# Second attention: ScalarE takes four of sixteen heads' exponentials straight from the scores; the token numbers, the statistics in the down projection and the order of the attention output are rewritten

### Which function is being tuned?

```python
# L0_ffn, its end: o is quantized, then the down projection; the residual is added
o = act_qdq(gate * up)
x = x + o @ lpbq_dequant(w_down).T
# L1_xattn: 16 heads of 16 features, 128 keys for each of 16 blocks
xn = _layernorm(x)
q, k, v = proj(xn, w_q, b_q), proj(ctx, w_k, b_k), proj(ctx, w_v, b_v)
scores = einsum('bhqd,bhkd->bhqk', q, k) / sqrt(16)
attn = softmax(scores, axis=-1)
out = einsum('bhqk,bhkd->bhqd', attn, v).transpose(0, 2, 1, 3).reshape(B, S, 256)
x = x + einsum('bsd,ed->bse', out, w_o) + b_o
# L1_ffn: 8 experts, the top 2 for each token, 2 groups of 8 blocks, capacity 160 per group and expert
router_probs = softmax(_layernorm(x) @ w_router)
gate, idx = top_k(router_probs, 2)
pos = cumsum(one_hot(idx), in token order, first choices first) - 1
expert_in = the rows whose pos < 160, for each expert          # 320 rows
h = relu(expert_in @ wi[e]);  expert_out = h @ wo[e]
x[row] += gate * expert_out
```

### Which lines change?

Four things. In the second attention VectorE's reduction gives the negated maximum, VectorE adds it to twelve heads only (8 and 4), and for the last four heads ScalarE takes the exponential straight from PSUM, one 128x128 activation per head with the maximum as bias; TensorE waits for these too before it overwrites the scores. The output scaling becomes one instruction instead of two, because the features keep the order of the heads and the rows of w_o are permuted as they are loaded (four DMAs of short runs, now ahead of the other three weights). In the down projection the statistics are split: variances at blocks 9 and 13, inverse roots one block later; GpSimd's first masked copy of the keys waits for the rounding of all 16 blocks instead of 8. In the routed layer the token numbers are made with the numbers as the stationary operand (32 columns) and SEL as the moving one (192 columns), 16 products in place of 32, copied to bf16 in SBUF, and turned and summed by four products with a column of two ones; they stand earlier in the expert before.

```diff
@@ -128,6 +128,7 @@
         ids = sb("ids", [P, 2 * NB + WIDE], BF16)
         pidx = sb("pidx", [P, 2], I32)
         par = sb("par", [P, 2])
+        pick = sb("pick", [P, 2], BF16)
         gb = sb("gb", [P, 2 * NH0])
         oscale = sb("oscale", [P, D])
@@ -249,7 +250,6 @@
         LG = XR[:, :, D:]
         r1 = sb("r1", [P, NB])
         gcol = sb("gcol", [P, 2, 3])
-        num = sb("num", [P, 2, 3])
         token = sb("token", [P, NE, 3], U32)
         OHs = XIT[:, 0:128].bitcast(BF16)
@@ -262,6 +262,8 @@
         segm = XIT[:, 1792:2048]
         LW = XIT[:, 2240:2368].rearrange("p (b e) -> p b e", b=NB)
         cidx_f = XIT[:, 2592:2592 + NG * SELW].rearrange("p (g c) -> p g c", g=NG)
+        digits = XIT[:, 3072:3456].bitcast(BF16).rearrange("p (u c) -> p u c", u=2)
         ids_f = XIT[:, 2560:2560 + 2 * NB].rearrange("p (b c) -> p b c", b=NB)
 
@@ -313,6 +315,8 @@
         BANK_OF = (1, 1, 0, 0)
+
+        VEC_HEADS = 12
         QUERY_BANK = ((2, 3), (6, 7), (4, 4), (4, 6))
         TURN_BANK = (4, 5, 4, 5, 4, 5, 6, 6)
 
@@ -351,7 +355,12 @@
             sp.dma_start(bk[:, :], A["L1_xattn_b_k"].rearrange("(k p) -> p k", p=P), allow_slow_non_contiguous=True).then_inc(s["late_in"], 16)
             sp.dma_start(bq[:, :], A["L1_xattn_b_q"].rearrange("(k p) -> p k", p=P), allow_slow_non_contiguous=True).then_inc(s["late_in"], 16)
             sp.dma_start(wrt[:, :, :], A["L1_ffn_w_router"].rearrange("(k p) e -> p k e", p=P)).then_inc(s["late_in"], 16)
-            for n, nme in ((1, "k"), (2, "v"), (0, "q"), (3, "o")):
+            for k in range(KD):
+                for e in range(2):
+                    sp.dma_start(LN[:, 3, k, :].rearrange("p (j e x) -> p j e x", j=4, e=2)[:, :, e],
+                                 A["L1_xattn_w_o"].rearrange("(k p) (e j x) -> k p e j x", p=P, e=2, j=4)[k, :, e]).then_inc(s["wo_in"], 16)
+            for n, nme in ((1, "k"), (2, "v"), (0, "q")):
                 sp.dma_start(LN[:, n], A[f"L1_xattn_w_{nme}"].rearrange("(k p) d -> p k d", p=P)).then_inc(s[f"w{nme}_in"], 16)
 
@@ -450,7 +459,7 @@
             def split_keys(b, u, h):
                 if isinstance(b, int) and b == 0:
-                    pool.wait_ge(s["oi_ready"], 8)
+                    pool.wait_ge(s["oi_ready"], NB)
                     pool.wait_ge(s["k_kept"], 8)
                 free_after(pool, s["scores"], b)
                 for r in range(2):
@@ -684,9 +693,18 @@
             q_out(0, 1)
             xt_copy(3)
+            def direct(b, u):
+                act.wait_ge(s["rm_ready"], b + 1)
+                if b >= 2:
+                    act.wait_ge(s["pt_tr"], 4 * (b - 2) + 4)
+                for h in range(VEC_HEADS, NH1):
+                    last = nc.scalar.activation(PR[:, u, h, :], pA[:, h // 4, (h % 4) * P:(h % 4 + 1) * P], ACT.Exp, bias=rm[:, u, h:h + 1])
+                last.then_inc(s["direct"], 1)
             def exps(b, u, e):
                 act.wait_ge(s["s_sub"], 2 * b + e + 1)
-                part = PR[:, u, e * NH1 // 2:(e + 1) * NH1 // 2, :]
+                part = PR[:, u, e * NH1 // 2:(NH1 // 2, VEC_HEADS)[e], :]
                 nc.scalar.activation(part, part, ACT.Exp).then_inc(s["p_ready"], 1)
             def os_copy(b, u):
@@ -732,6 +750,7 @@
                     pt_copy(y, y % 2, 1)
                     pt_copy(y, y % 2, 2)
                 if x < NB:
+                    direct(x, x % 2)
                     exps(x, x % 2, 0)
                 if 0 <= y < NB:
                     pt_copy(y, y % 2, 3)
@@ -819,7 +838,10 @@
             dve.wait_ge(s["consts"], 1)
             link(V_.tensor_scalar(pidx[:, 1:2], pidx[:, 0:1], 16, None, ALU.bitwise_and))
             V_.tensor_scalar(par[:, 0:1], pidx[:, 1:2], 0.0, None, ALU.is_equal)
-            V_.tensor_scalar(par[:, 1:2], pidx[:, 1:2], 0.0, None, ALU.is_gt)
+            link(V_.tensor_scalar(par[:, 1:2], pidx[:, 1:2], 0.0, None, ALU.is_gt))
+            link(V_.tensor_scalar(pidx[:, 1:2], pidx[:, 0:1], 31, None, ALU.bitwise_and))
+            V_.tensor_scalar(pick[:, 0:1], pidx[:, 1:2], 2.0, None, ALU.is_lt)
+            V_.tensor_scalar(pick[:, 1:2], pidx[:, 1:2], 2.0, None, ALU.is_lt)
             link(V_.tensor_copy(ident_b[:, :], ident[:, :]))
 
@@ -1121,10 +1143,14 @@
                     stats3(t - 2)
                 if t == 9:
                     dve.wait_ge(s["row_stats"], NB + 8)
-                    moments(3, 8, D)
+                    variances(8, D)
+                if t == 10:
+                    inverse_roots(3, 8)
                 if t == 13:
                     dve.wait_ge(s["row_stats"], NB + 12)
-                    moments(4, 4, D, None, 8)
+                    variances(4, D, None, 8)
+                if t == 14:
+                    inverse_roots(4, 4, None, 8)
                 if 10 <= t < NB:
                     norm3(t - 10)
             dve.wait_ge(s["row_stats"], 2 * NB)
@@ -1146,16 +1172,15 @@
                 V_.reciprocal(rs[:, u, :], o[:, :, DH1]).then_inc(s["rs_ready"], 1)
                 dve.wait_ge(s["rs_ready"], b + 1)
                 free_after(dve, s["a_tr"], b)
-                for e in range(2):
-                    last = V_.tensor_tensor(AO[:, u, :].rearrange("p (e j r d) -> p e j r d", e=2, j=4, r=2)[:, e], o.rearrange("p (j e r) d -> p e j r d", j=4, e=2)[:, e, :, :, 0:DH1],
-                                            rs[:, u, :].rearrange("p (j e r) -> p e j r", j=4, e=2)[:, e].unsqueeze(3).broadcast_to([P, 4, 2, DH1]), ALU.mult)
-                last.then_inc(s["ao_ready"], 1)
+                V_.tensor_tensor(AO[:, u, :].rearrange("p (h d) -> p h d", h=NH1), o[:, :, 0:DH1], rs[:, u, :].unsqueeze(2).broadcast_to([P, NH1, DH1]), ALU.mult).then_inc(s["ao_ready"], 1)
             sco = pA[:, :, :].rearrange("p j (k n) -> p (j k) n", n=P)
             def row_max(b, u):
                 dve.wait_ge(s["scores"], b + 1)
-                V_.tensor_reduce(rm[:, u, :], sco, AX.X, ALU.max).then_inc(s["rm_ready"], 1)
+                V_.tensor_reduce(rm[:, u, :], sco, AX.X, ALU.max, negate=True).then_inc(s["rm_ready"], 1)
             def less_max(b, u):
                 dve.wait_ge(s["rm_ready"], b + 1)
@@ -1163,8 +1188,8 @@
                     if b >= 2:
                         dve.wait_ge(s["pt_tr"], 4 * (b - 2) + 2 * e + 2)
-                    part = slice(e * NH1 // 2, (e + 1) * NH1 // 2)
-                    V_.tensor_tensor(PR[:, u, part], sco[:, part], rm[:, u, part].unsqueeze(2).broadcast_to([P, NH1 // 2, P]), ALU.subtract).then_inc(s["s_sub"], 1)
+                    part = slice(e * NH1 // 2, (NH1 // 2, VEC_HEADS)[e])
+                    V_.tensor_tensor(PR[:, u, part], sco[:, part], rm[:, u, part].unsqueeze(2).broadcast_to([P, part.stop - part.start, P]), ALU.add).then_inc(s["s_sub"], 1)
             for t in range(NB + 4):
                 if 0 <= t - 4 < NB:
                     stats4(t - 4)
@@ -1246,13 +1271,10 @@
             def number(e, u, h):
                 dve.wait_ge(s["id_done"], e + 1)
-                chunks = ((P, 0, 2), (ROWS - 2 * P, 2, 3))
-                for n, c, c1 in chunks:
-                    last = V_.tensor_reduce(num[0:n, u, c:c1], ps[7][0:n, 2 * c:2 * c1].rearrange("p (c i) -> p c i", i=2), AX.X, ALU.add)
-                last.then_inc(s["num_ready"], 1)
-                dve.wait_ge(s["num_ready"], e + 1)
-                for n, c, c1 in chunks:
-                    last = V_.tensor_scalar(token[0:n, cols(e, 1), c:c1].squeeze(1), num[0:n, u, c:c1], float(NB * S), None, ALU.add)
+                V_.tensor_copy(digits[:, u, :], ps[7][:, 0:NG * SELW]).then_inc(s["id_kept"], 1)
+                dve.wait_ge(s["id_sum"], e + 1)
+                for n, c, c1 in ((P, 0, 2), (ROWS - 2 * P, 2, 3)):
+                    last = V_.tensor_scalar(token[0:n, cols(e, 1), c:c1].squeeze(1), ps[7][0:n, NG * SELW + c:NG * SELW + c1], float(NB * S), None, ALU.add)
                 last.then_inc(s["token_ready"], 1)
             def gate_column(e, u, h):
@@ -1401,7 +1423,7 @@
                 if i >= 2:
                     pe.wait_ge(s["wtr_copied"], i - 1)
                 if n >= 9:
-                    pe.wait_ge(s[f"w{'qkvo'[n - 9]}_in"], 16)
+                    pe.wait_ge(s[f"w{'qkvo'[n - 9]}_in"], 64 if n == 12 else 16)
                 else:
                     pe.wait_ge(s["w_q"], NB if n >= 6 else 2 * NB // 3 + 1)
                 for k in range(2):
@@ -1538,6 +1560,7 @@
                 pe.wait_ge(s["km_ready"], b + 1)
                 if b >= 1:
                     pe.wait_ge(s["s_sub"], 2 * b)
+                    pe.wait_ge(s["direct"], b)
                 for e in range(2):
                     for j in range(4):
                         last = mm(ps[j][:, 2 * e * P:(2 * e + 2) * P], XITv[32 * j:32 * j + 32, e, b * P:(b + 1) * P],
@@ -1715,14 +1738,23 @@
                 u = e % 2
                 if e >= 1:
                     pe.wait_ge(s["token_ready"], e)
```

(26 more changed lines are left out.)

### What does the profiler show before the change?

How to read it: one execution, slowest core, us unless ns; L and a number is a source line. 1 busy time by engine, 2 the same in 40 slices (tenths; PEclk the granted TensorE clock), 3 DMA queues, 4 the chain that set the end, 5 groups by cost and what they waited for, 6 DMA issues and landing times.

```text
span 630.1 us, 9662 instructions
## 1 busy us (share of the span) xinstructions
PE 527.4 (84%) x3406; PEld 374.7 (59%) x3406; DVE 390.2 (62%) x953; ACT 290.5 (46%) x556; POOL 153.7 (24%) x218
## 2 busy tenths in 40 slices
PE   1869999899899500798999999987499999999994
PEld 1548866644344200687757677765377777777773
DVE  5766789754389978778699799966623321333011
ACT  1526667633499868200268788864021122112220
POOL 2715533000000000002032232202024544354531
PEclk9969999999899855799999999999699999999998
DMA  8800000000000000430000011004015453544410
GB/s 236 275 1 2 2 1 1 2 0 1 0 0 0 1 1 0 143 124 1 1 1 2 1 36 35 2 34 167 5 32 175 128 192 114 173 142 164 127 47 21
DMA packets 30154, 37.59 MB, mean 60 GB/s; under 512 B 6560, under 2 KB 25888, under 8 KB 30112
## 3 DMA queue, kind: packets, MB, share of 16 engines
q1 hardware_dynamic: 27040, 29.07, 14.1%
q0 software_dynamic: 3072, 7.95, 4.4%
HBM read 30.14 MB, written 6.88 MB: 59 GB/s over the span
## 4 chain that ended last, share of the span: by engine, by line
PE 56%; DVE 25%; ACT 7%; issue 7%; SPq 1%; DMA 1%; DVEq 0%; POOL 0%; POOLq 0%; ACTq 0%
PE pA L1748 11%; PE pB L1766 9%; PE pC L1511 6%; DVE rm L1158 5%; PE pA L1473 3%; ACT arena L577 2%; PE pC L1759 2%; PE pC L1385 2%; PE pC L1473 2%; PE pB L1473 2%; DVE arena L1078 2%; DVE arena L1167 2%; PE pC L1723 1%; PE pA L1366 1%; DVE am L1011 1%
## 5 line engine op out<-in xcount | busy, mean ns | idle before, releaser
L457 POOL TENSOR_TENSOR arena<-KT,par 128x256 f32<-128x256 f32 x32 | 19.6, 634 | 256.6 <-DVE arena L1098 178.5
L1748 PE MATMUL pA<-arena 128*128 128x320 f32 x256 | 72.2, 436 | 0.9 <-ACT arena L765 0.9
L772 ACT ACTIVATE arena<-pA 128x320 f32<-128x320 f32 x64 | 28.0, 437 | 73.7 <-PE pA L1748 65.3
L1748 PEld LDWEIGHTS pA<-arena 128*128 128x128 f32 x256 | 48.0, 190 | 19.5 <-ACT arena L765 1.0
L1766 PE MATMUL pB<-arena 128*128 128x256 f32 x256 | 59.3, 385 | 0.0
L1766 PEld LDWEIGHTS pB<-arena 128*128 128x128 f32 x256 | 47.4, 190 | 9.4 <-issue 3.1
L1011 DVE TENSOR_REDUCE am<-arena 128x1 f32<-128x512 f32 (+1 forms) x48 | 32.0, 682 | 22.5 <-ACT arena L614 22.5
L1511 PE MATMUL pC<-wdnT,arena 128*128 128x256 f32 x192 | 42.9, 381 | 3.2 <-DVE arena L1098 3.2
L1511 PEld LDWEIGHTS pC<-wdnT,arena 128*128 128x128 f32 x192 | 36.0, 190 | 9.2 <-DVE arena L1098 4.2
L1296 PE MATMUL pB<-ident 128*128 128x128 f32 x80 | 14.3, 359 | 31.0 <-DVE arena L1078 31.0
L490 POOL DMA_INDIRECT arena<-token_rows,token x24 | 24.3, 1013 | 64.8 <-issue 33.7
(11 more groups left out here) (298 smaller groups left out, 1149.2 us busy)
## 6 DMA issues: line engine op xcount, KB each, us to landing
arena<-in_L_ffn_wi SPq DMA_DIRECT2D x8, 1024.0 KB
arena<-in_L_ffn_wo SPq DMA_DIRECT2D x8, 1024.0 KB, 5.8
X<-in_x SPq DMA_DIRECT2D x4, 512.0 KB, 5.8
arena<-in_ctx SPq DMA_DIRECT2D x4, 512.0 KB, 5.7
out<-X SPq DMA_DIRECT2D x4, 512.0 KB, 3.0
token_rows<-arena SPq DMA_DIRECT2D x4, 512.0 KB, 3.5
arena<-in_L_ffn_w_up SPq DMA_DIRECT2D x1, 768.0 KB, 8.9
arena<-in_L_ffn_w_gate SPq DMA_DIRECT2D x1, 768.0 KB, 10.3
```

The costliest lines, as they stand in the source:

```text
L772: nc.scalar.activation(HT[:, u, f, :], ps[2 + f % 2][:, 0:ROWS], ACT.Relu).then_inc(s["h_relu"], 1)
L1748: last = mm(ps[2 + f % 2][:, 0:ROWS], WI[:, u, k, f * P:(f + 1) * P], XET[:, u, k, :], start=(k == 0), stop=(k == KD - 1))
```

### What were the times without the change?

| what | value |
|---|---|
| time, median of 3 (lowest, highest) | 630.05 us (629.38, 630.79) |
| the profiled execution: its own time, and its span in the trace | 631.85 us, 630.1 us |
| busy over the span: PE, DVE, ACT, POOL | 527.4, 390.2, 290.5, 153.7 us |
| second attention, 340 to 400 us: PE, DVE, ACT busy of 60 | 57.21, 55.46, 48.20 us |
| one block of it in the steady part (row maximum to row maximum) | 6.03 us |
| routed experts, 460 to 630 us: PE, DVE, ACT busy of 170 | 160.49, 42.20, 34.11 us |
| chain that ended last: PE, DVE, ACT, issue | 56%, 25%, 7%, 7% |

### What was expected?

It took TensorE, VectorE and ScalarE as close together in the second attention, and TensorE as setting the routed layer's time. Terms 2 + 1.3 + 2.6 + 0.4 = 6.3 us gave 623.8 us, range 619.0 to 627.5 us.

### Did it help?

The kernel needs nearly the same time, 0.47% less.

The changed kernel takes 627.35 us, median of 8 runs (626.91 to 628.99), beside 630.49 us for the kernel before (629.38 to 632.43): a ratio of 0.9953, 95% interval 0.9938 to 0.9968. That is 3.1 us faster, half of the 6.3 us that were forecast. A second series with the same kernel gave 626.82 us beside 630.61 us, 3.8 us less, and a ratio of 0.9945 (0.9929 to 0.9961).

What follows compares the result with a forecast made beforehand.

Steps and rivals of the forecast that it cites:

- The down projection: Down projection: split statistics and GpSimd's later start give back about 1.3 us of TensorE's 1.78 us wait and slow rounding pass.
- The attention: Second attention: a block falls from 6.03 to about 5.9 us, 2 us over sixteen blocks.
- The mechanism of the steady block: Second attention, per block: VectorE drops to some 5.4 us, ScalarE rises to about 5.75 plus waits, TensorE stays at 5.75.
- the first blocks: Second attention: more of the 2 us comes in the first of the sixteen blocks, where ScalarE has room.
- The price of the token product in later experts: Routed layer: each token product falls from 1.09 to about 0.7 us, some 0.4 us seven times, 2.6 us in all.
- The first expert: Routed layer: the first expert, whose token numbers nothing hides, gains perhaps 0.4 us.
- The rival: Second attention: ScalarE becomes the loop at 6.4 us a block, kernel takes 632 us; slower by over 0.2% given 0.05.

### Why the kernel gained half of what was forecast

The main cause of the miss: the three stages that were to become shorter did, by 4.6 us in all, but the start of the routed layer took 2.2 to 2.7 us of it back, in the first expert alone. There TensorE ran at half its clock for a while and stood for the second expert's rows. And about 1.7 us of the 3.1 us measured came from a side effect that has nothing to do with the purpose of the change.

- **The down projection was forecast to give 1.3 us and gave 1.4.** From its first product to the first scores it took 48.6 instead of 50.0 us, in every trace that had the split statistics and the later start of GpSimd. The wait of TensorE there fell from 1.78 to 0.37 us. No run parted the two edits.
- **The attention was forecast at 5.9 us a block and 2 us in all; it runs at 5.87 us and gave 1.5.** The stage took 116.5 instead of 118.0 us, and 117.8 us with ScalarE's share alone removed. The mechanism of the steady block was right: VectorE got free (34.50 busy of 38 us, 5.3 us a block, as forecast), and ScalarE became the engine that releases the next scores (35.91 of 38 us, 5.5 us a block, where 5.75 were forecast). Wrong was that the first blocks would give more. Up to the seventh scores the stage took 41.5 instead of 41.2 us; only the nine steps behind them gained, 0.16 us each. What holds the first blocks is open.
- **The price of the token product in later experts was mis-sized.** The forecast was 0.4 us each, 2.6 us in all (its own terms, seven times 1.09 less 0.7, make 2.7). An expert fell from 20.07 to 19.80 us, 0.27 us each, and from the second turn on 1.7 us were gained. The product did fall from 1.09 to 0.44 us, but the four small products after it take 0.18 us, and the second break in the hidden products costs 0.2 us more: they sum to 9.01 us with two breaks and 8.81 with one. The small products are cheap as a row, not as an interruption. Together with the loss in the first expert that makes the token rewrite worth next to nothing: the changed kernel with the old token product took 626.96 us, with the new one 627.35 and 626.82.
- **The first expert was forecast to gain 0.4 us. This is the step that failed.** From the first to the second turn (the transpose of an expert's gathered rows) it took 20.3 and 19.8 us in two traces of the changed kernel, 17.6 in two of the kernel before. Two losses are in it. First, TensorE's clock fell to the 1.2 GHz level for 3.4 us (granted 0.55 and 0.60 in two stretches of 2 us), which cost 1.7 us: 16 products in 6.26 instead of 4.57 us. With the old token product in the changed kernel only this loss was there, and the stage took 19.3 us. Second, the turn of the second expert's tokens stands two groups after the product, so that the gathers began 10.3 us after the first hidden product (the slow clock is in that) instead of 7.0 us, and TensorE stood 1.16 and 0.64 us for the rows. With the token rewrite alone in the kernel before only this loss was there, with a wait of 0.76 us, and the stage took 18.3 us. With the second expert's tokens moved two groups ahead that wait was gone and the kernel took 626.00 us (0.9936); the interval overlaps that of the changed kernel.
- **What the clock's fall goes with.** The filler is a fixed number of products without a use that keep TensorE busy until the first expert's rows land. The fall was there in all five traces with the 116.5 us attention in which TensorE also stood 0.3 to 1.4 us for the first rows, with the old and the new token product alike. It was absent in all five with an attention of 117.8 us or more, though in three of these TensorE stood 0.27 to 0.33 us too. It was also absent in the one where 25 instead of 20 filler products closed the gap; there it came some 20 us later, behind a wait of 1.27 us. The filler lasts longer while the clock is slow. In the changed kernel the clock rose 3.3 us behind the filler's start; its 20 products took 6.30 us and ended 1.0 us ahead of the rows. With ScalarE's share removed the clock rose after 5.5 us, they took 7.33 us and closed the gap by themselves. So the 1.3 us that ScalarE's share gave in its stage were worth nothing in the whole: without it the kernel took 626.14 us (0.9931), and in its trace the way from the first down product to the last addition was 1.0 to 1.2 us shorter than in the two of the changed kernel. The Trainium skill, in "TensorE: Matmul & The Clock Gate", Part 1 on the HAM clock gate, under "What's actually happening", says that activity is watched in a window that is free-running and does not start with the kernel. By that, a shift of the whole stage by a microsecond can decide whether the same idle time costs anything. The traces fit this and do not prove it: in one the clock fell with TensorE standing 0.31 and 0.85 us, in three it held with 0.27 to 0.33 and 0.85 us. That the fall came out alike in both traces of the changed kernel rests on two executions of 18, and how often it comes in the others is open.
- **The part ahead of the change had no term in the forecast, and became shorter.** The first down product came at 264.6 and 264.3 us in the two traces of the kernel before, and between 260.4 and 263.1 us in all nine others. All nine have three instructions more on VectorE in the trace, early in the kernel, for a small tile of ones. Adding these and the tile alone to the kernel before gave 628.91 beside 630.61 us (0.9972, interval 0.9957 to 0.9988, or 0.8 to 2.7 us), with all later stages unchanged. The token rewrite alone gave 0.9940, of which its own stages show 1.3 us; in its trace the other 2.3 us are this shift. In the profiled executions the shift of the whole change is 3 us, more than the medians leave room for. Both profiled executions of the kernel before were 0.6 to 1.4 us above the medians of its series, with a granted clock of 0.937 that only six of its 62 recorded executions have. So 0.8 us of the shift is a loop of VectorE that ran alike in every trace of either sort, and the part that the clock has in it may belong to these executions and not to the kernel.
- **The rival was right in kind and wrong in size.** It said that ScalarE becomes the loop at 6.4 us a block. ScalarE did become what holds the loop, at 5.87 us, and the attention was shorter and not longer.

The sum, in stages of the two second traces: -1.37 -1.57 +0.52 +2.23 -1.65 = -1.84 us by the change itself, against -6.3 forecast. With the 1.7 us of the side effect timed by itself that makes 3.5 us, and the two series measured 3.1 and 3.8. Of the four terms the down projection came out as forecast, the attention (2 forecast, 1.5 measured) and the later experts (2.6 and 1.7) were too large, and the first expert had the wrong sign. That the gain is above 3 us and not near 1.8 is luck: the side effect was in no term.

### What carries over to other kernels?

Look at what stands behind a stage that is made shorter: where the next stage waits for a DMA, and TensorE is kept warm with a fixed number of filler products, a gain of one or two microseconds can come back as a fallen clock. When a small piece of work is cut into two parts on an in-order engine, price the second interruption, and place the first consumer of the result (here the gathers) by when it must start, not by the cheapest slot. And before a gain of 0.3% is credited to an edit, time the edit's inert part alone, and compare the stages that nobody touched.

### What did the runs show of the hardware?

Code that is not changed can change its time. In the kernel before, VectorE's loop of product and maximum leaves a gap of 0.24 to 0.26 us ahead of every other maximum; with three instructions more, at 5 us, some 220 us ahead of the loop, that gap is not there. Timeline of the kernel before:
```profile
241.79 0.95 DVE L1078 TENSOR_TENSOR arena<-XIT 128x768 int16 x1
242.99 0.95 DVE L1082 TENSOR_REDUCE am<-arena  x1 [0.25 <-DVE arena L1078]
```
The same place in the kernel before with only the tile of ones:
```profile
243.77 0.95 DVE L1082 TENSOR_TENSOR arena<-XIT 128x768 int16 x1
244.85 0.95 DVE L1086 TENSOR_REDUCE am<-arena  x1
```
From product to maximum it is 1.20 against 1.08 us, every second time, 0.8 us over the loop. Whether it is the place of the loop's instructions in memory or the addresses of the tiles behind the new one was not tried. Most of what is left between those traces, 1.4 us, is the clock: after the same pause at 166 us, 8 products took 5.40 instead of 6.77 us. Whether that comes with the tile is not shown.

The 16 token products of 192 columns with 32 stationary columns took 0.44 us in the chain. They write in turn to four strips of 32 partitions. In the trace the four of a round start 2 to 5 ns apart, and a round starts 82 to 93 ns behind the one before; of the 32 products in the kernel before, each starts 28 to 34 ns behind the last, but for one pause between the two groups. So a round of four of the new products costs what some three of the old ones did, and there are four rounds.
